# Two expert stages worked in blocks of 128 rows that are sent to their experts by index, the turns written out

**Profile.** One profiled execution on the slowest core, in us unless ns is written; L12 is line 12 of the kernel. 1 busy time (PEld: TensorE's weight loads), 2 busy tenths in 40 slices (PEclk: granted clock), 3 DMA queues, 4 the chain that ended last, 5 costly groups with the idle time before them and its releaser, 6 DMA issues.

```text
span 2253.1 us, 33694 instructions
## 1 busy us (share of the span) xinstructions
PE 1815.1 (81%) x11536; PEld 1465.9 (65%) x11536; DVE 1127.6 (50%) x3260; ACT 921.1 (41%) x2584; POOL 302.1 (13%) x295
## 2 busy tenths in 40 slices
PE   6886877989788687798978967778887786787898
PEld 5774765758677466675867745657676774575667
DVE  4456563255445666325545566632454456653345
ACT  1154554243215555433312555543331246454333
POOL 0004131000000422000000043200000004310000
PEclk9987987999899898799989989879898998887999
DMA  5100001010110000110011000011001100001100
GB/s 240 52 1 1 1 1 64 28 48 6 63 52 1 1 1 1 64 57 19 6 63 52 1 1 1 1 64 75 1 7 62 52 1 1 1 1 64 75 1 10
DMA packets 8099, 69.90 MB, mean 31 GB/s; under 512 B 624, under 2 KB 5232, under 8 KB 5360
## 3 DMA queue, kind: packets, MB, share of 16 engines
q1 hardware_dynamic: 7920, 67.63, 7.6%
HBM read 66.58 MB, written 1.05 MB: 30 GB/s over the span
## 4 chain that ended last, share of the span: by engine, by line
PE 50%; issue 25%; DVE 12%; POOL 6%; ACT 6%; DMA 1%; DVEq 0%; POOLq 0%; SPq 0%; ACTq 0%
PE P L500 47%; POOL tiny L2025 2%; POOL rstd L2011 2%; ACT scr L1258 1%; DVE tiny L1594 1%; PE P L512 1%; POOL scr L2033 1%; PE P L730 1%; DVE scr L1666 1%; ACT opr L1157 1%; DVE x L1463 1%; POOL scr L425 1%; ACT opr L1249 1%; DVE scr L1809 1%; DVE stats L1451 1%
## 5 line engine op out<-in xcount | busy, mean ns | idle before, releaser
L500 PE MATMUL P<-scr 128*32 128x256 f32 (+4 forms) x2112 | 267.2, 349 | 17.2 <-ACT scr L1258 8.2
L2011 POOL TENSOR_TENSOR rstd<-ve,const 128x2 f32<-128x2 f32 x80 | 56.9, 711 | 1524.0 <-DVE ve L1457 1501.8
L500 PE MATMUL P<-opr 128*128 128x256 f32 (+1 forms) x896 | 211.0, 333 | 45.6 <-ACT opr L1164 33.9
L500 PEld LDWEIGHTS P<-scr 128*128 128x128 f32 (+2 forms) x2112 | 183.8, 153 | 71.8 <-issue 21.0
L500 PEld LDWEIGHTS P<-opr 128*128 128x128 f32 x896 | 159.7, 218 | 93.0 <-issue 46.1
L500 PE MATMUL P<-xT,region_a 128*128 128x256 f32 x640 | 164.2, 409 | 0.2 <-DVE scr L1785 0.2
L500 PEld LDWEIGHTS P<-region_a,scr 128*128 128x128 f32 x1152 | 138.7, 192 | 19.5 <-issue 7.8
L500 PE MATMUL P<-region_a,scr 128*128 128x128 f32 x1152 | 141.6, 276 | 11.6 <-DVE res L1537 4.6
L500 PE MATMUL P<-xT,region_b 128*128 128x256 f32 x576 | 144.6, 396 | 2.7 <-DVE scr L1856 2.7
L1676 DVE CUSTOM_DVE_ANT_0 scr<-P,const,tiny 128x128 f32<-128x128 f32 (+1 forms) x256 | 92.6, 414 | 100.9 <-PE P L500 100.9
L500 PEld LDWEIGHTS P<-xT,region_a 128*128 128x128 f32 x640 | 128.2, 208 | 18.3 <-DVE scr L1785 0.6
(11 more groups left out here) (194 smaller groups left out, 3234.8 us busy)
## 6 DMA issues: line engine op xcount, KB each, us to landing
region_a<-in_l SPq DMA_DIRECT2D x5, 4096.0 KB, 12.5
region_b<-in_l SPq DMA_DIRECT2D x4, 3456.0 KB, 11.7
region_b<-in_l SPq DMA_DIRECT2D x4, 3114.0 KB, 10.2
region_a<-in_l SPq DMA_DIRECT2D x4, 2816.0 KB, 10.4
small<-in_small SPq DMA_DIRECT2D x1, 2588.0 KB, 23.6
const<-in_const SPq DMA_DIRECT2D x1, 1304.5 KB, 6.4
region_b<-in_constr SPq DMA_DIRECT2D x1, 1280.0 KB, 9.1
x<-in_x SPq DMA_DIRECT2D x10, 128.0 KB, 2.2
```

What stands on the lines that cost most here:

```text
L500: return pe.matmul(out_, lhsT, rhs, start=start, stop=stop)
L2011: g.tensor_tensor(rstd[s][:, :], ve[s][:, :], C("mhalf", 0, 2), ALU.pow).then_inc(rstd_ready[s], 1)
```

**Timings so far.**

| what | before |
|---|---|
| time, median of 3 runs | 2255.66 us (2255.62 to 2259.49) |
| span of the profiled execution | 2253.1 us |
| TensorE matmuls busy | 1815.1 us, 81% |
| VectorE / ScalarE / GpSimd busy | 1127.6 / 921.1 / 302.1 us |
| mean granted TensorE clock | 0.890 |
| first matmul | at 14.10 us |
| chain that ended last | PE 50%, issue 25%, DVE 12%, POOL 6%, ACT 6% |
| DMA over the span | 69.90 MB, mean 31 GB/s |

**Task.**

```python
x = L0_attn_x
x = _layernorm(x + _L0_attn_ref(x, L0_attn_W), axis=-1)
x = _layernorm(x + _L0_ffn_ref(x, ...), axis=-1)      # L1 of the kernel
...                                                   # L2 to L6
x = _layernorm(x + _L3_ffn_ref(x, ...), axis=-1)      # L7 of the kernel

def _L0_ffn_ref(x, gate_w, gate_b, expert_bias, w1, b1, w2, b2):
    gate_logits = jnp.einsum('bsd,ed->bse', x, gate_w) + gate_b + expert_bias
    top_idx = jnp.argmax(gate_logits, axis=-1)
    out = jnp.zeros_like(x)
    for e in range(NUM_EXPERTS):                      # 8; D 128, F 512
        mask = (top_idx == e)[..., None].astype(x.dtype)
        h = jax.nn.relu(jnp.einsum('bsd,df->bsf', x, w1[e]) + b1[e])
        out = out + mask * (jnp.einsum('bsf,fd->bsd', h, w2[e]) + b2[e])
    return out

def _L3_ffn_ref(x, Wg_s, Wu_s, Wd_s, Wg, Wu, Wd, Wr, rb):
    def _expert(x, Wg, Wu, Wd):                       # D 128, I 256
        return jax.nn.silu(x @ Wg.T) * (x @ Wu.T) @ Wd.T
    out = _expert(x, Wg_s, Wu_s, Wd_s)
    probs = jax.nn.sigmoid(jnp.einsum('bsh,eh->bse', x, Wr) + rb)
    scores, idx = jax.lax.top_k(probs, 2)
    cw = (jax.nn.one_hot(idx, 8, dtype=x.dtype) * scores[..., None]).sum(-2)
    for e in range(8):
        out = out + cw[..., e:e + 1] * _expert(x, Wg[e], Wu[e], Wd[e])
    return out
```

**Modification.** All eight sequences stay on chip, in `xall` (16 tiles of 128 rows). The first attention (L0) and the routing of L1 run for all sequences ahead of the turns, four sequences at a time. VectorE counts the rows of each expert and works out, for each row, its slot in a table whose blocks of 128 rows each belong to one expert, and for each block its expert. GpSimd scatters the rows to this table in DRAM, one indexed transfer for each tile of 128 rows. Then 23 blocks (L1) are worked: for each, SyncE reads the expert's number into a register, loads that expert's weights and the block's rows, and stores the block's result to a second table; GpSimd gathers the results back by index. Stages L2 to L6, L7's routing and its shared expert follow in four turns, now written out four times instead of a loop, so that waits have constants. After the last turn L7's rows are scattered twice (two experts for each), 39 blocks are worked in the same way, and the results gathered, weighted, normed and stored. The weights of L3 and of L5 are loaded once and stay.

```diff
+TILES = NSEQ * SEQ // 128
+BLOCKS1 = TILES + E0 - 1
+BLOCKS7 = 2 * TILES + E0 - 1
+N_ROW1 = 2 * F0 + 4 + D
+N_ROW7 = 2 * I3 + 2 * D
+XB, WB, YB = 4, 4, 2
...
-            with sp.Fori(0, TURNS) as c:
-
-                for s in S2:
-                    sp.wait_ge(x_ready[s], x_ready.at(c, -1))
-                sp.dma_start(region_b[:, 0:2 * N_L3W], l3_in).then_inc(s_wb, 16)
...
-                sp.dma_start(region_a[:, 0:N_L1W], l1_in).then_inc(s_wa, 16)
-                for s in S2:
-                    sp.wait_ge(x_ready[s], x_ready.at(c, n_x - 1))
-                    sp.dma_start(out[2 * c + s, :, :].rearrange("(t p) d -> p t d", p=128), x[s][:, :, :]
-                                 ).then_inc(out_done[s], 16)
...
+            def load_w(n):
+                w, b, _ = of_block(n)
+                table, row = ((l1_in, N_ROW1), (l7_in, N_ROW7))[w]
+                if b == 0:
+                    sp.wait_ge(s_experts, w + 1)
+                e = sp.value_load(expert[0:1, w, b:b + 1], min_val=0, max_val=E0 - 1)
+                if n >= WB:
+                    sp.wait_ge(b_down, n - WB + 1)
+                    sp.wait_ge(b_y, n - WB + 1)
+                sp.dma_start(blk_w[n % WB][:, 0:row], table[bass.ds(e, 1), :, :].rearrange("o p r -> p (o r)")).then_inc(b_w_in[n % WB], 16)
+
+            def load_x(n):
+                w, b, _ = of_block(n)
+                if b == 0:
+                    sp.wait_ge(s_scattered, 16 * TILES * (3 if w else 1))
+                if n >= XB:
+                    sp.wait_ge(b_xTp, n - XB + 1)
+                sp.dma_start(blk_x[n % XB], table_in[w][128 * b:128 * b + 128, :]).then_inc(b_x_in[n % XB], 16)
+
+            def store_y(n):
+                w, b, _ = of_block(n)
+                sp.wait_ge(b_y, n + 1)
+                sp.dma_start(table_out[w][128 * b:128 * b + 128, :], blk_y[n % YB]).then_inc(b_y_out[n % YB], 16)
+
+            def blocks(first, many):
+                for n in range(first, first + 3):
+                    load_w(n)
+                for n in range(first, first + 3):
+                    load_x(n)
+                for n in range(first, first + many):
+                    store_y(n)
+                    if n + 3 < first + many:
+                        load_w(n + 3)
+                        load_x(n + 3)
...
+            def block_turn(n):
+                pe.wait_ge(b_x_in[n % XB], 16 * (n // XB + 1))
+                if n >= 2:
+                    pe.wait_ge(b_xT, n - 1)
+                pe.transpose(bank_t[n % 2][:, 0:128], blk_x[n % XB], ident).then_inc(b_xTp, 1)
+
+            def block_up(n):
+                pe.wait_ge(b_xT, n + 1)
+                pe.wait_ge(b_w_in[n % WB], 16 * (n // WB + 1))
+                if n >= 3:
+                    pe.wait_ge(b_hidden[(n - 3) % 2], (n - 3) // 2 + 1)
+                for f in range(4):
+                    ins = mm(bank_u[n % 3][:, 128 * f:128 * f + 128], blk_w[n % WB][:, 128 * f:128 * f + 128], blk_xT[n % 2])
+                ins.then_inc(b_up, 1)
+
+            def block_down(n):
+                w, _, _ = of_block(n)
+                pe.wait_ge(b_hidden[n % 2], n // 2 + 1)
+                if n >= 2:
+                    pe.wait_ge(b_y, n - 1)
+                k, at = (2, 2 * I3) if w else (4, F0)
+                for f in range(k):
+                    ins = mm(bank_y[n % 2][:, 0:128], blk_h[n % 2][:, 128 * f:128 * f + 128], blk_w[n % WB][:, at + D * f:at + D * f + D], f == 0, f == k - 1)
+                ins.then_inc(b_down, 1)
+
+            def blocks(first, many):
+                block_turn(first)
+                block_turn(first + 1)
+                block_up(first)
+                for n in range(first, first + many):
+                    if n + 2 < first + many:
+                        block_turn(n + 2)
+                    if n + 1 < first + many:
+                        block_up(n + 1)
+                    block_down(n)
...
+            def scatter(w):
+
+                pool.wait_ge(s_slots, w + 1)
+                if w == 0:
+                    pool.wait_ge(s_clear, 32)
+                for k in range(1 + w):
+                    for t in range(TILES):
+                        g.indirect_dma_start(table_in[w], bass.IndirectOffsetOnAxis(ap=slots[:, k, t:t + 1], axis=0),
+                                             xall[:, t, :], None).then_inc(s_scattered, 16)
+
+            def gather(w, c):
+                if c == 0:
+                    last = (BLOCKS1, BLOCKS1 + BLOCKS7)[w]
+                    for n in range(YB):
+                        pool.wait_ge(b_y_out[n], 16 * ((last - n + YB - 1) // YB))
+                for k in range(1 + w):
+                    dst = got[k] if w else ball
+                    for t in range(4 * c, 4 * c + 4):
+                        g.indirect_dma_start(dst[:, t, :], None, table_out[w],
+                                             bass.IndirectOffsetOnAxis(ap=slots[:, k, t:t + 1], axis=0)).then_inc(s_gathered[c], 16)
```

More of the change, by code:

```diff
@@ L24 @@
 ACT = mybir.ActivationFunctionType
-X = mybir.AxisListType.X
+X_AXIS = mybir.AxisListType.X
 D = 128
@@ L264, in build, with X, kept @@
         ident = C("ident")
-        x = [sb(f"x{s}", [128, 2, D]) for s in S2]
+        xall = sb("xall", [128, TILES, D])
+        ball = sb("ball", [128, TILES, D])
+        onehot = sb("onehot", [128, 3, TILES, E0])
+        mix = sb("mix", [128, TILES, 2])
+        slots = sb("slots", [128, 2, TILES], U32)
+        expert = sb("expert", [128, 2, BLOCKS7], U32)
+        def X(c, s):
+            at = 2 * (STREAMS * c + s)
+            return xall[:, at:at + 2, :]
+        def kept(c, s):
+            at = 2 * (STREAMS * c + s)
+            return ball[:, at:at + 2, :]
         res = [sb(f"res{s}", [128, 2, D]) for s in S2]
@@ L275, in build @@
         rstd = [sb(f"rstd{s}", [128, 2]) for s in S2]
-        tiny = [sb(f"tiny{s}", [128, 224]) for s in S2]
-        idx = [sb(f"idx{s}", [128, 2, 8], U32) for s in S2]
+        tiny = [sb(f"tiny{s}", [128, 192]) for s in S2]
+        idx = [sb(f"idx{v}", [128, 2, 8], U32) for v in range(4)]
         scr = [sb(f"scr{s}", [128, 6144]) for s in S2]
@@ L298, in build, with first_view @@
         mT = [opr[s][:, 4096:4352] for s in S2]
[L301 to L306, removed]
+        V4 = range(4)
+        def first_view(v, at, *dims):
+            return view(v // 2, 2048 * (v % 2) + at, *dims)
+        l0_e = [first_view(v, 0, 3, 256) for v in V4]
+        l0_r = [first_view(v, 768, 2, 256) for v in V4]
+        l0_v = [first_view(v, 1280, 2, 132) for v in V4]
+        l0_kvs = [first_view(v, 1544, 132) for v in V4]
+        l0_xT = [first_view(v, 1792, 256) for v in V4]
+        l0_tiny = [tiny[v // 2][:, 96 * (v % 2):96 * (v % 2) + 96] for v in V4]
+        l0_res = [first_view(v, 0, 2, 128) for v in V4]
+        bank_a = [P[v // 2][2 * (v % 2)] for v in V4]
+        bank_b = [P[v // 2][2 * (v % 2) + 1] for v in V4]
+        route = view(1, 4096, 1024)
+        xpos_table, xpos_scale = view(1, 5120, 2, 2, 128), view(1, 5632, 512)
+        blk_x = [view(0, 4096 + 128 * n, 128) for n in range(XB)]
+        blk_xT = [view(0, 4608 + 128 * n, 128) for n in range(2)]
+        blk_y = [view(0, 4864 + 128 * n, 128) for n in range(YB)]
+        blk_h = [view(0, 5120 + 512 * n, 512) for n in range(2)]
+        blk_w = [region_a[:, N_ROW1 * n:N_ROW1 * n + N_ROW1] for n in range(WB)]
+        got = [view(1, 2048 * n, TILES, 128) for n in range(2)]
+        bank_t = [P[0][0], P[0][1]]
+        bank_u = [P[0][2], P[0][3], P[1][0]]
+        bank_y = [P[1][1], P[1][2]]
+        bank_r = P[1][3]
+        ex_h = [view(s, 0, 2, 256) for s in S2]
         ex_g = [view(s, 2048, 2, 256) for s in S2]
@@ L368, in build @@
[L368 to L372, removed]
+        pe_first = [sem(f"pe_first{v}") for v in V4]
+        act_first = [sem(f"act_first{v}") for v in V4]
@@ new lines, in build @@
+        dve_first = [sem(f"dve_first{v}") for v in V4]
+        pool_first = [sem(f"pool_first{v}") for v in V4]
+        A_XT, A_QKV, A_STATE, A_READ, A_XT2, A_LOGITS, N_PE_FIRST = range(7)
+        A_COPY, A_EXPS, A_COPY2, N_ACT_FIRST = range(4)
+        A_ELU, A_KEEP, A_VAR, A_NORMED, A_MASK, N_DVE_FIRST = range(6)
+        s_ranks, s_slots, s_experts = sem("s_ranks"), sem("s_slots"), sem("s_experts")
+        s_scattered, s_gathered = sem("s_scattered"), [sem(f"s_gathered{c}") for c in range(TURNS)]
@@ L373, in build @@
+        b_x_in, b_w_in = [sem(f"b_x_in{n}") for n in range(XB)], [sem(f"b_w_in{n}") for n in range(WB)]
+        b_y_out = [sem(f"b_y_out{n}") for n in range(YB)]
+        b_xTp, b_xT, b_up, b_silu, b_down, b_y = (sem(f"b_{n}") for n in ("xTp", "xT", "up", "silu", "down", "y"))
+        b_hidden = [sem(f"b_hidden{n}") for n in range(2)]
+        s_last_var, s_last_rstd, s_last = sem("s_last_var"), sem("s_last_rstd"), sem("s_last")
         l2_ct, l2_cts, l2_kp, l2_qp, l2_split, l2_v, l2_vs, l2_xb = (signal(n) for n in
@@ L436, in __call__, with of_block, table @@
```

(245 more changed lines are left out.)

652 lines of the change are left out of this document (261 added, 391 removed).

**Forecast.** TensorE bounds the expert stages before; after, blocks were to wait for transfers. Blocks 397 us plus 70, 47, 80 and 104 around them made 698 against 612, 86 slower: 2340 us, range 2210 to 2450.

**Outcome.** The kernel now needs 9.2% more time.

| | before | after |
|---|---|---|
| median | 2255.81 us (4 runs, 2255.62 to 2259.49) | 2464.26 us (4 runs, 2462.39 to 2468.57) |
| ratio | | 1.0922, 95% interval 1.0908 to 1.0937 |
| span of the profiled execution | 2253.1 us | 2463.6 us |
| TensorE matmuls busy | 1815.1 us, 81% | 1590.2 us, 65% |
| mean granted TensorE clock | 0.890 | 0.785 |

The account below looks back on a forecast made before the run.

Parts of the forecast that it names:

- The direction: Whole kernel: the change was forecast 86 us slower; chances faster 0.24, same 0.03, slower 0.73.
- the mechanism of the waits: Expert blocks of L1 and L7: they wait for transfers instead of TensorE, 7.1 and 6.0 us a block.
- the order of issue on SyncE's queue: L1 and L7 blocks: rows n+3 are issued only behind the store of block n, so the prefetch hides nothing.
- The expert matmuls saved: L1 and L7: most expert matmuls go; those left would take 102 us were TensorE still the bound.
- the sum for the blocks: 23 L1 blocks at 7.1 us and 39 L7 blocks at 6.0: landing, VectorE and issue, matmuls; 397 us.
- the clock in one sentence: TensorE in the blocks: an interrupted TensorE may lose clock; 0.60 was granted after the turn's end.
- the ring: L1 and L7 blocks: block n's result, its store, loads of n+3, landing, TensorE's turning; 7.1 and 6.0 us.
- The landing times: L1 and L7 blocks: weights and the rows behind them estimated at 4.1 and 3.4 us to landing.
- The stages around the blocks: Start and first attention 70 us; routing, indexed transfers and landings 47; shared expert, routing, norm 80; second routing to store 104.
- An indexed transfer: Scatters and gathers around the blocks: 1.2 us each, 20 in the first routing term; no row priced one.
- The second routing and the end: After the last turn: second routing, 64 transfers, last norm and store, estimated at 104 us.
- The rival: Blocks and transfers: rows land in 2.2 us, blocks 5.2 and 4.7, indexed transfers 0.7, ending at 2200; faster given 0.24.

**Why the time came out 208 us longer, where 86 was forecast.**

The direction and the mechanism of the waits were right, and the size was outside the range: 2340 us forecast (2210 to 2450), 2464.26 measured. The forecast left one thing out of its sum: the lower clock that TensorE is granted in such a ring.

**The main cause is the order of issue on SyncE's queue**, as forecast: the rows of block n+3 are issued behind the store of block n, and TensorE turns them right behind the down matmuls of n, so three blocks of lead in the code are none in time, and each block from the fourth of its stage on (56 of 62) pays a round trip through the queue and DRAM. Issuing the same loads ahead of that store, with nothing else changed, took the kernel from 2464.3 to 2212.5 us, below the 2257.4 of the kernel before, run beside it. The 252 us of this one swap, with the rise of the clock that came with it, are more than the whole loss of 208.

**The expert matmuls saved.** The forecast put what is left of them at 102 us, if TensorE were still the bound. It wasn't, and they took twice as long: TensorE was busy 86 and 117 us, 203 in all, in block stages of 196 and 292 us.

**The step that failed is the sum for the blocks: 7.1 us x 23 and 6.0 x 39, 397 us. It measured 488.** The term that was mis-sized in it is the matmuls, taken at full clock at 1.9 us (L1) and 1.5 (L7) a block; the forecast named the clock in one sentence, which entered no term. In the trace the parts of one step, from one turning of rows to the next, are these (medians of 20 steps of L1 and 36 of L7; the forecast's time to landing is taken from the issue of the weights):

| part of a step | forecast, L1 and L7 | measured, L1 and L7 |
|---|---|---|
| matmuls, up to VectorE's copy | 1.9 and 1.5 us | 3.93 and 3.07 us |
| VectorE, store, reading the expert's number, up to the issue of the weights | 1 and 1 us | 1.45 and 1.45 us |
| issue of the weights to the turning of the landed rows | 4.1 and 3.4 us | 4.01 and 3.31 us |

On the mean a step took 9.3 and 7.9 us instead of 7.1 and 6.0, which is 111 us more over 56 steps. That the sum was only 91 short is luck: it charged a whole step for each of the six blocks whose rows are loaded ahead, 39 us, where all that lies outside the ring in both stages took 19.

With 3.9 and 3.1 us of matmuls between waits of about 5, the granted clock in the block stages was 0.60 and 0.56, so mostly the lower of TensorE's two levels, 1.2 GHz instead of 2.4. The up and down matmuls of an L1 block took 3.43 us in a traced step, and 1.96 (202.38 to 204.34) in a step at the full clock, in the kernel whose TensorE was kept busy with matmuls that nothing reads while it waited. At the full clock a whole block took 2.1 and 1.7 us there, so by estimate some 12 of the 101 us of extra matmul time lie in the block's own estimate and some 89 in the clock. Keeping TensorE busy brought the clock to 0.92 and 0.99 and took 66 us off. It gave back less than 89, since some steps of L1 stayed at the lower level and in L7 VectorE's product and copy became the later link.

The Trainium skill describes such a case in "TensorE: Matmul & The Clock Gate", section "HAM oscillation — how this bites in real kernels": a loop whose short bursts of matmuls wait for a transfer at every step starts each burst at the lower clock. This trace agrees, by the 0.60 and 0.56, and by the turning of rows that opens each burst: it took 0.42 to 0.48 us in all 62 blocks, and 0.33 (median) with TensorE kept busy.

**The landing times were nearly right**, as the table shows: 4.1 and 3.4 us were estimated, 4.01 and 3.31 measured. (The 592 and 393 KB of weights in the forecast are the 578 and 384 KB of the profile, in units of 1000 bytes instead of 1024.) VectorE and issue were put at 1 us and took 1.45; about 0.8 us of it lies between the end of the store's issue and the start of the weights', where the queue reads the expert's number. That the rows queue behind the weights holds: with the rows issued first they landed in 1.8 instead of 2.9 us after their own issue (median), and the kernel took 2315.4 us.

The Trainium skill, "DMA: Bandwidth & Descriptors", section "Queues, rings and completion order", says that on each DMA engine the descriptors of a queue are consumed in ring order. The 1.8 against 2.9 us agree with it.

**The stages around the blocks** were put at 301 us (70 + 47 + 80 + 104) and took 331, 30 more: 75.5 for start and first attention; 29.6 + 25.4 = 55.0 for the first routing, scatter, gather and norm; 3 x 18.8 + 13.0 = 69.4 for the shared expert and what joins the turns; 53.0 + 78.5 = 131.5 for the second routing and the end. An indexed transfer was put at 1.2 us and came every 1.26. The second routing and the end were the term that was most short, by 28. A part of it is likely that GpSimd's queue holds the gathers of the next sequences behind the power of this norm, so that each pair of sequences pays landing, sum and norm in turn (L2175 the gathers, L2266 the power). From GpSimd's timeline after:

```profile
2396.57 0.94 POOL L2175 DMA_INDIRECT scr<-rows_out,slots  x1 [0.30 <-issue]
2401.52 0.76 POOL L2266 TENSOR_TENSOR rstd<-ve,const 128x2 f32<-128x2 f32 x1 [4.01 <-DVE ve L2128]
...
2404.70 1.01 POOL L2175 DMA_INDIRECT scr<-rows_out,slots  x1 [0.18 <-issue]
```

From the start of the last gather of one pair to that of the first of the next pass 8.1 us, three times in the end stage, where 1.26 lies between two gathers of a pair. This is read from the trace; taking it away was not tried.

**The sum.** 488 + 331 = 819 us, where the kernel before spent 612 on the same stages: 207 more, and 208 was measured. The stages L2 to L6, left as they were in the forecast, did stay (409.2 us in the first turn against 410.0 in the last turn before).

**The rival** (rows that don't queue behind the weights, indexed transfers at 0.7 us, 2200 us) did not come true in the changed kernel. Its first half was worth 149 us when made true by issuing the rows ahead of the weights. A step then still took 6.3 and 5.4 us on the mean instead of the rival's 5.2 and 4.7, at a granted clock of 0.62 and 0.64.

**What to carry to other kernels.**

A prefetch is as deep as the event it is issued behind, not as the number of its buffers: on an in-order queue, look what the load of step n+k stands behind, and whether its consumer comes right after that. When work on the matrix engine becomes short bursts between waits, price its matmuls at the clock that such a stretch is granted, not at that of the dense stage they come from. Gathering rows to save matmuls does not pay by the matmuls saved, but by the loop that is left around the gathered blocks, its waits and its routing: here 62 blocks instead of dense experts lost 9.2%, and won 2.1% (interval 1.9 to 2.4%) once the loads went out one step sooner.

**What the runs showed of the hardware that was not expected.**

- An indexed transfer had no price in any row of the kernel before; the forecast's 1.2 us was close. One of 128 rows of 512 bytes held GpSimd for 0.94 to 0.97 us (up to 1.20 for the first of a series) with 0.30 us to the next, in both directions; scatters landed 2.2 us after issue, gathers 2.5 (medians).
- Reading an expert's number into a register of SyncE, with the instructions behind it, kept the queue for about 0.8 us at every block of the ring, between the end of one issue and the start of the next.
- Filling TensorE's waits with matmuls that nothing reads made the kernel 66 us faster (2397.9 against 2464.3 us), with the granted clock of the two block stages at 0.92 and 0.99 instead of 0.60 and 0.56.
